# Pre-norm attention and ternary feed-forward layer: the five middle batches of the attention written out on every engine instead of looped

## The edit

`batch_ring` no longer writes a loop for batches 1 to 5. It calls `body` five times with a constant batch number, on all five engines. With the loop go its counter, the compare-and-branch at its end, the hint on DVE, and the register instructions that work out waits and addresses. No instruction that computes is added, taken away or moved to another place in its engine's order.

```diff
-        def batch_ring(eng, body, drain, after_pre=None, hint=False):
+        def batch_ring(eng, body, drain, after_pre=None, written_out=True):
             body(PRE, (0, -1))
             if after_pre:
                 after_pre()
             body(FIRST, (0, 0))
-            with nc.Fori(0, B - 3, engines=[eng.engine], hint_back_edge=hint) as r:
-                body(MID, (r, 1))
+            if written_out:
+                for n in range(1, B - 2):
+                    body(MID, (0, n))
+            else:
+                with nc.Fori(0, B - 3, engines=[eng.engine]) as r:
+                    body(MID, (r, 1))
             body(LATE, (0, B - 2))
             body(LAST, (0, B - 1))
             drain()
...
-            batch_ring(dve, body, drain, after_pre, hint=True)
+            batch_ring(dve, body, drain, after_pre, written_out=True)
```

## What the kernel has to compute

```python
x = x + attn(layernorm(x), Wq, Wk, Wv, Wo)         # x: (8, 512, 256)
    # Q, K, V = h @ Wq, h @ Wk, h @ Wv; 16 heads of 64, 4 key heads
    # P = softmax(Q K^T / 8 with the sink-and-window mask); Y = P V; Y @ Wo
x = x + ffn(layernorm(x), ln1_g, ln1_b, w1, b1, ln2_g, ln2_b, w2, b2)
    # h = layer_norm(x); h = gelu(h @ ternary(w1).T + b1); h = layer_norm(h)
    # h @ ternary(w2).T + b2
```

## Where the time went without the edit

| what | us |
|---|---|
| median of 3 runs (644.90 to 645.61) | 644.95 |
| the profiled execution's own time | 645.22 |
| its span, first to last instruction | 643.4 |
| PE busy | 620.8 |
| ACT busy | 503.8 |
| DVE busy | 489.2 |
| POOL busy | 326.3 |

### Its profile

How to read it: one execution, slowest core, us unless ns; L and a number is a source line. 1 busy time by engine, 2 the same in 40 slices (tenths; PEclk the granted TensorE clock), 3 DMA queues, 4 the chain that set the end, 5 groups by cost and what they waited for, 6 DMA issues and landing times.

```text
span 643.4 us, 17216 instructions
## 1 busy us (share of the span) xinstructions
PE 620.8 (96%) x4936; PEld 526.2 (82%) x4936; DVE 489.2 (76%) x2463; ACT 503.8 (78%) x1629; POOL 326.3 (51%) x346
## 2 busy tenths in 40 slices
PE   7999999999999999999999989999898999999997
PEld 6867888788787888878888877878677999999886
DVE  7676677678767777776876767787768888888984
ACT  4679877877877786886877777768786999999894
POOL 2454443444444444444435344443336788788774
PEclk9999999999999999999999999999999999999999
DMA  7524010001001000100100010012000000000001
GB/s 205 202 77 139 7 33 23 2 9 46 0 5 33 17 0 20 35 0 5 34 16 4 19 36 2 6 36 92 1 2 9 26 33 24 24 31 26 25 25 42
DMA packets 23611, 21.99 MB, mean 34 GB/s; under 512 B 4928, under 2 KB 22800, under 8 KB 23568
## 3 DMA queue, kind: packets, MB, share of 16 engines
q1 hardware_dynamic: 22752, 19.90, 10.4%
q10 hardware_dynamic: 816, 1.57, 0.7%
HBM read 10.23 MB, written 4.19 MB: 22 GB/s over the span
## 4 chain that ended last, share of the span: by engine, by line
PE 84%; ACT 5%; DVE 5%; issue 3%; SPq 1%; POOL 1%; DMA 0%; DVEq 0%; ACTq 0%; POOLq 0%
PE ps_job L1156 13%; PE ps_job L1157 10%; PE ps_job L1158 10%; PE ps_score L1175 10%; PE ps_y L1207 9%; PE ps_pt L1186 8%; PE ps_z L1149 4%; PE ps_z L1150 4%; PE ps_o L1149 4%; PE ps_o L1150 4%; PE ps_th L1305 4%; ACT probs L663 3%; PE ps_job L1227 1%; SPq L474 1%; PE ps_tx L1324 1%
## 5 line engine op out<-in xcount | busy, mean ns | idle before, releaser
L663 ACT ACTIVATE probs<-probs,neg_max 120x128 f32<-120x128 f32 (+3 forms) x544 | 207.0, 383 | 105.9 <-DVE neg_max L883 105.8
L563 POOL TENSOR_TENSOR probs<-probs,row_rec 120x512 f32<-120x512 f32 (+1 forms) x144 | 137.0, 952 | 248.4 <-DVE row_rec L896 248.4
L663 ACT ACTIVATION_READ_ACCUMULATOR probs<-probs,neg_max 120x1 f32 (+2 forms) x544 | 102.5, 188 | 0.0
L883 DVE CUSTOM_DVE_ANT_0 probs<-ps_score,mask_block 120x128 f32<-120x128 f32 (+1 forms) x416 | 92.5, 281 | 9.6 <-issue 9.6
L588 POOL TENSOR_TENSOR q<-w_raw,gain 128x1024 f32<-128x1024 f32 x32 | 77.0, 2406 | 37.0 <-ACT w_raw L729 37.0
L1207 PE MATMUL ps_y<-pt,v_all 128*64 128x240 f32 (+3 forms) x576 | 71.3, 368 | 8.8 <-issue 5.5
L1156 PE MATMUL ps_job<-wo_hi,y_hi 128*128 128x256 f32 x256 | 77.9, 304 | 0.3 <-DVE x_all L860 0.3
L1175 PE MATMUL ps_score<-kb,q 64*120 64x128 f32 (+3 forms) x1088 | 77.8, 281 | 0.3 <-DVE q L832 0.3
L1175 PEld LDWEIGHTS ps_score<-kb,q 64*120 64x120 f32 (+2 forms) x1088 | 64.4, 180 | 15.0 <-issue 9.1
L1158 PE MATMUL ps_job<-wo_hi,y_lo 128*128 128x256 f32 x256 | 71.9, 281 | 0.0
L1157 PE MATMUL ps_job<-wo_lo,y_hi 128*128 128x256 f32 x256 | 71.8, 281 | 0.0
(11 more groups left out here) (154 smaller groups left out, 1565.0 us busy)
## 6 DMA issues: line engine op xcount, KB each, us to landing
x_all<-in_L_attn_X_dram SPq DMA_DIRECT2D x8, 512.0 KB, 3.5
out_dram<-pt SPq DMA_DIRECT2D x32, 128.0 KB, 1.7
w_raw<-in_L_ffn_w_dram SPq DMA_DIRECT2D x2, 1024.0 KB, 7.6
v_all<-v_st SPq DMA_DIRECT2D x16, 112.0 KB
st_wq<-in_L_attn_Wq_dram ACTq DMA_DIRECT2D x1, 1024.0 KB, 6.6
st_wo<-in_L_attn_Wo_dram SPq DMA_DIRECT2D x4, 256.0 KB, 4.2
v_all<-v_st SPq DMA_DIRECT2D x16, 64.0 KB
v_all<-v_all SPq DMA_DIRECT2D x56, 4.0 KB
```

The source lines that it names most:

```text
L563: pool.tensor_tensor(p, p, row_rec[0:un.rows, un.slot, 0:2 * un.groups].unsqueeze(2) .to_broadcast([un.rows, 2 * un.groups, un.keys]), ALU ...
L663: last = act.activation(p, p, ACT.Exp, scale=-1.0, bias=neg_max[0:un.rows, un.slot, 2 * r + g:2 * r + g + 1], accum_out=row_sum[0:un.rows, ...
L883: last = dve.tensor_tensor_reduce(probs[0:un.rows, u // 2 % 3, un.slot, group, 0:un.keys], ps_score[g][0:un.rows, col:col + un.keys], mask ...
```

## Expected

PE was taken to bound the kernel, busy 96% of the span. From 645.22 us, 1.66 for DVE's stop and 0.45 for the late move were subtracted and 0 added for fetches: 643.11, predicted as 643.1, range 642.4 to 644.7.

## On the chip

Change in run time: -0.35%.

The changed kernel takes **643.07 us** (median of eight runs, 642.76 to 644.97) and the kernel before 645.32 beside it (eight runs, 644.90 to 646.87): a ratio of 0.9965, with a 95% interval of 0.9956 to 0.9975. It is faster by 0.35%, and the forecast was 643.1. The profiled execution took 642.88 us with a span of 641.1, against 645.22 and 643.4 before.

The account below looks back on a forecast made before the run.

Parts of the forecast that it names:

- DVE's stop behind the loop: Round 3 of LATE: DVE waits for code not fetched behind the loop; removing the loop gains 1.66 us (bounds 0 to 1.66).
- The rival that the stop isn't the loop's: LATE: DVE's stop has another reason and stays, 645.2 us less 0.45; within the no-gain case, chance 0.15.
- DVE's other twenty "issue" waits: DVE before mask operations: 10.1 us in all, 0.5 each, read as straight code having no stop like LATE's.
- The late move in MID1: SP's eight moves of the values in MID1: the loop's first-pass fetch delays them; 0.45 us gained (bounds 0 to 0.45).
- The register instructions: PE in the middle batches: removing register work gains 0, bounded above by 0.11 us a batch, 0.55 for five.
- a pitch below 55.3 us: Middle batches: sign that the prediction is wrong, meaning loop work had been on PE's path.
- The back edge at 0: Loop's end: the taken branch costs PE nothing readable, the seam being 12.92 us either way; 0 us gained.
- the 1.63 of the rival: Back edges: each of four taken branches costs a fetch, 6.5 us in all, giving 636.6; chance 0.08 together with register work.
- The added fetches at 0: MID2 to MID5 fetch their code, some 16 packets on q8 and 24 on q14; taken as 0 us (range 0 to 1.8).
- half of it: Middle batches: DVE's stop goes but one batch still has a late move, 643.56 us, or 644.0 with a second; chance 0.23.
- the rival that DVE starves in straight code: MID2 to MID5: DVE waits for each packet, 1.63 us of PE each, 23 us, giving 668; chance 0.07 with other fetch stops.
- the packet alone thus doesn't do it: SP's moves: LATE has a q8 packet in the same round without PE waiting for a move; supports the 0.45 us gain.
- the sum: Whole kernel: 645.22 - 1.66 - 0.45 + 0 = 643.11 us, the likeliest case; chance 0.47.

## Afterwards

### Why the prediction was right, and where it was wrong

The forecast 643.11 stands beside 642.88 for the profiled execution and 643.07 for the median. The agreement is closer than the steps deserve, and part of it is luck: one step missed, one term was measured from the wrong base, and several small losses made up for both.

**DVE's stop behind the loop: right in mechanism, 1.66 was too small.** The rival that the stop isn't the loop's is refuted three times: it goes with the loop, it goes with the hint, and it doubles with a second exit. Its price is 57.15 - 55.27 = 1.88 us with DVE alone written out, where LATE has no other fault, and 57.15 - 55.28 = 1.87 without the hint. The 1.66 came from taking a middle batch as the base, and the middle batches had 0.18 us of register work that LATE, with constants, doesn't have. In the changed kernel only 1.59 arrives. There the product of round 4 in LATE starts 1.02 us behind its scores (376.93) and not 0.77, since ACT's copy pt ends as late as 377.86:

```profile
377.95 1.03 PE L1211 MATMUL ps_y<-pt,v_all 128*64 128x240 f32 x8 [0.19 <-issue]
```

ACT is behind from its softmax of round 1 on. This is its first exponential there, in the changed kernel and with DVE alone written out:

```profile
360.98 0.40 ACT L667 ACTIVATE probs<-probs,neg_max 120x128 f32<-120x128 f32 x1 [1.51 <-DVE neg_max L887]
```

```profile
360.49 0.40 ACT L667 ACTIVATE probs<-probs,neg_max 120x128 f32<-120x128 f32 x1 [1.23 <-DVE neg_max L887]
```

It starts 8.55 us behind the first scores of LATE (352.43) and not 8.27 (352.22), though DVE's row maximum ends 8.17 behind them in both. The kernel with all but DVE written out has the same 0.28 us there; the kernel before, and DVE written out alone or with PE, don't have it. It thus comes with ACT, POOL or SP written out; whether ACT waits for code there isn't shown.

The prediction took DVE's other twenty "issue" waits as of the same kind as the stop. They were waits for PE's scores, so they said nothing about straight code; that straight code has no such stop is shown by the changed kernel itself.

**The late move in MID1: right in size.** MID1's 0.63 us less are 0.45 for the move and the 0.18 that MID3 has too. The packet of q8 now begins 0.24 us behind the seventh move (97.02 for 96.78), where it began 0.48 ahead of it (96.17 for 96.65). This fits the reading that the fetch had delayed the move, but doesn't prove it.

**The register instructions: this step missed.** "The price is 0", with a bound of 0.11 us a batch, was wrong; a clean batch is 0.18 us shorter, beyond the bound. The prediction named the sign for it (a pitch below 55.3 us), and it came. Two readings failed. The price was read at the step from round 5 to round 6, where PE waits for no one, and the work was on the path in round 4, in PE's own wait for pt and in DVE's chain to it. And the bound was read from PE's idle time, but PE's busy time is modelled and held some of the waiting: 55.39 us became 55.28 for the same 467 groups.

**The back edge at 0** is right for the hinted loop: the kernel with DVE's loop unhinted shows what it costs otherwise, 0.66 us a turn and not the 1.63 of the rival. All four taken branches lie between 126 and 361 us, the first at 130.8; the prediction counted the first out.

**The added fetches at 0: nearly, and by another way than feared.** The counts were 17 packets for the 16 on q8 and 18 for the 24 on q14. In the changed kernel PE waits for no move in the middle batches, so "half of it" did not come true there. But MID4 is 0.20 longer than the others. In its round 3 DVE pauses between two mask operations of one group (DVE in order, MID4):

```profile
261.73 0.28 DVE L887 CUSTOM_DVE_ANT_0 probs<-ps_score,mask_block 120x128 f32<-120x128 f32 x1
...
262.14 0.29 DVE L887 CUSTOM_DVE_ANT_0 probs<-ps_score,mask_block 120x128 f32<-120x128 f32 x1
```

The second mask operation follows the first after 0.41 us instead of 0.21, everything behind it on DVE and ACT is 0.2 late, and the copy pt ends at 267.04, 0.85 behind its scores instead of 0.65. All four kernels with DVE written out have a pitch of MID4 that is longer (55.47, 55.54, 55.40, 55.58), and the pause shows in the same mask operations in all four. It looks like the rival that DVE starves in straight code, with one pause of 0.2 us where it had fourteen of 2. That it is a wait for code is read from its sort and place (a group of mask operations in round 3, as in LATE before), and no run takes it away.

The step's argument that "the packet alone thus doesn't do it" is weakened: in the kernel with DVE and PE written out the late move of MID5 has one packet beside it, with DVE and ACT on time. In all kernels the late one of the eight moves was the seventh, and a packet began within about half a microsecond ahead of it to 0.2 us behind. A move of another group was late as well, without a wait of PE: at 157.59 us in the changed kernel, 1.33 us for 0.55, with a packet of q8 0.22 ahead of it. But packets 0.1 to 0.35 us behind the seventh move delayed nothing in other batches. So what makes a packet delay a move, or whether it is the packet at all, stays open; the start of a packet wasn't tried as a variable of its own.

**What offset the miss.** The shorter batches MID1, MID2, MID3 and MID5 make, in this order, 0.18 + 0.17 + 0.18 + 0.23 = 0.76 us that weren't in the sum (MID4's own 0.2 was lost to the pause). Against them stand 0.34 at the start (first scores 22.21 for 21.87), 0.15 behind LATE, and 0.07 of the LATE term: 0.76 - 0.56 = 0.20, and the profiled execution came out 0.23 below the sum. The start isn't the change's: the load of x landed after 4.3 to 5.3 us over all the kernels, 4.8 in the one that keeps every loop and drops the hint, and the first scores followed it.

### What to carry to other kernels

Look at what follows the last turn of a hinted loop before looking at the turns: in this kernel the hint moved the wait for code from the back edge to the code behind the exit, up to 21 us behind it, and writing out the one engine that has it on the path gave here all that writing out five gave. DVE alone had 0.9951 (0.9939 to 0.9964), and all five 0.9965 (0.9956 to 0.9975); the intervals overlap, but it brings 11 fetches into the middle batches instead of 35. A price of 0 for register work has to be read at the step where the bounding engine waits for another one, and the idle time of a pipelined engine is no upper bound for it.

### What the runs showed that was not expected

An instruction fetch may cost without anyone waiting for code: where a packet fell beside SP's seventh move the eight took 6.41 us instead of 5.42, and PE waited for a move for 0.56 us, and for 0.9 in the kernel with DVE and PE written out. That the packet is the cause is argued, not shown.

The granted clock can fall after a stop of PE and need not. In LAST, PE stops for 1.80 us in both kernels; in the changed one the clock then went to 0.50 for two microseconds, and in the kernel before it stayed at 1.00 (stretches of the changed kernel, then of the kernel before):

```profile
457.50:459.50 2.00, 2.00 (x11) 2.00 (x11) 1.82 (x19) 1.87 (x9) 0.00 (x0) 0.50 0.00 0
```

```profile
460.00:462.00 2.00, 2.00 (x20) 2.00 (x20) 1.83 (x19) 1.88 (x9) 0.00 (x0) 1.00 0.00 0
```

There PE did 11 groups in 2 us instead of 20, and still little of it is left at the end, since the next product waits for other engines anyway: from the X job of LATE to the copy of y_hi it is 246.45 us here and 246.30 before.

The clock of one and the same kernel differs between executions. Of the 29 runs of the kernel before, eleven of the twelve shortest (644.79 to 645.42 us) have a mean granted clock of 1.000 over the span, and the other seventeen (645.71 to 646.75) 0.994 to 0.997. So some of the distance between the medians of two kernels can be the clock behind a stop, on top of the stop itself; the runs don't separate the two.

With ACT, POOL and SP written out ACT's copy pt ended 0.12 us later, not earlier. Which of the three does it, and why, isn't shown.
